# Second pass of a gated recurrence with slot memory: slot-product matmuls of neighbouring tile pairs in one run, the last tile in two halves

## The diff under test

From block 1 on, tiles 0 and 1 begin with their slot products (start=True) and end with the products ys x Wo; tiles 2 and 3 keep the old order. So the slot products that close tiles 2 and 3 of a block stand directly ahead of those that open tiles 0 and 1 of the next. In block 0 both runs of slot products come after all four tiles. In the last block tiles 2 and 3 also begin with the slot products, and tile 3 finishes its two halves of 512 columns one after the other, each with an addition and a store of its own.

```diff
-    for n in range(NPH):
-        out_ys(n, 0)
-        out_ys(n, 1)
-        if n == 0:
-            st_svw()
-            out_ys(n, 2)
-            pe.wait_ge(sem["se_svw"], 1)
-        out_slots(n, 0)
-        if n > 0:
-            out_ys(n, 2)
-        out_ys(n, 3)
-        out_slots(n, 1)
+    pe.wait_ge(sem["ld_Wo"], 16)
+    free_banks(0, 0)
+    out_ys(0, 0, True, False)
+    free_banks(0, 1)
+    out_ys(0, 1, True, False)
+    st_svw()
+    out_ys(0, 2, True, False)
+    free_banks(0, 3)
+    out_ys(0, 3, True, False)
+    out_slots(0, 0, False)
+    out_slots(0, 1, False)
+    for n in range(1, NPH):
+        free_banks(n, 0)
+        free_banks(n, 1)
+        out_slots(n, 0, True)
+        ys_landed(n)
+        out_ys(n, 0, False, True)
+        out_ys(n, 1, False, True)
+        free_banks(n, 2)
+        if n < NPH - 1:
+            out_ys(n, 2, True, False)
+            free_banks(n, 3)
+            out_ys(n, 3, True, False)
+            out_slots(n, 1, False)
+        else:
+            free_banks(n, 3)
+            out_slots(n, 1, True)
+            out_ys(n, 2, False, True)
+            out_ys_halves(n, 3)
...
+    def free_banks(n, i):
...
+        if n >= 1:
+            pe.wait_ge(sem["ve_add"], (n - 1) * TPT + i + 1)
...
+    def out_ys_halves(n, i):
+
+        for f in range(2):
+            for k in range(ND):
+                mm = pe.matmul(t.bank[2 * i + f], t.yo[n % NYB][:, k, i * 128:(i + 1) * 128],
+                               t.Wo[:, k, f * 512:(f + 1) * 512], start=False, stop=(k == ND - 1))
+            mm.then_inc(sem["pe_o"], 1)
...
+    for f in range(2):
+        ve.wait_ge(sem["pe_o"], NPH * TPT + f)
+        ve.tensor_add(t.xo[n % NXB][:, i, f * 512:(f + 1) * 512], t.bank[2 * i + f],
+                      t.xo[n % NXB][:, i, f * 512:(f + 1) * 512]).then_inc(sem["ve_add"], 1)
...
+    for f in range(2):
+        se.wait_ge(sem["ve_add"], NPH * TPT + f)
+        se.dma_start(out=t.o_out[ORDER[n] * TP + i * 128:ORDER[n] * TP + (i + 1) * 128,
+                                 f * 512:(f + 1) * 512],
+                     in_=t.xo[n % NXB][:, i, f * 512:(f + 1) * 512]).then_inc(sem["st_last"], 16)
```

More of the change, by code:

```diff
@@ L72 @@
     + [f"ld_xo{i}" for i in range(NXB)] + [f"ld_ys{i}" for i in range(NYB)]
-    + [f"st_o{i}" for i in range(NXB)]
+    + [f"st_o{i}" for i in range(NXB)] + ["st_last"]
     + ["pe_s0T", "pe_bh", "pe_xT", "pe_h", "pe_l", "pe_slot", "pe_aT", "pe_w", "pe_k", "pe_u",
@@ L167, in sync_program @@
     for i in range(NXB):
-        sy.wait_ge(sem[f"st_o{i}"], 64 * len(range(i, NPH, NXB)))
+        sy.wait_ge(sem[f"st_o{i}"], 64 * len(range(i, NPH, NXB)) - 16 * (i == (NPH - 1) % NXB))
+    sy.wait_ge(sem["st_last"], 32)
 def gpsimd_program(gp, t, sem):
@@ L548, in tensor_program @@
                         st_sv()
-    def out_ys(n, i):
+    def free_banks(n, i):
         if n == 0 and i == 0:
-            pe.wait_ge(sem["ld_Wo"], 16)
             pe.wait_ge(sem["se_s"], NPH * ND)
@@ L558, in out_ys, with ys_landed, out_slots @@
             pe.wait_ge(sem["se_svw"], 1)
-        if n == 1 and i == 0:
+        if n >= 1:
+            pe.wait_ge(sem["ve_add"], (n - 1) * TPT + i + 1)
+    def ys_landed(n):
+        if n == 1:
             pe.wait_ge(sem["ve_ys"], NPH * ND)
-        if n >= 2 and i == 0:
+        if n >= 2:
             pe.wait_ge(sem[f"ld_ys{n % NYB}"], 16 * len(range(n % NYB if n % NYB >= 2 else n % NYB + NYB,
                                                               n + 1, NYB)))
-        if n >= 1:
-            pe.wait_ge(sem["ve_add"], (n - 1) * TPT + i + 1)
+    def out_ys(n, i, first, last):
         for k in range(ND):
             for f in range(2):
-                pe.matmul(t.bank[2 * i + f], t.yo[n % NYB][:, k, i * 128:(i + 1) * 128],
-                          t.Wo[:, k, f * 512:(f + 1) * 512], start=(k == 0), stop=False)
-    def out_slots(n, a):
+                mm = pe.matmul(t.bank[2 * i + f], t.yo[n % NYB][:, k, i * 128:(i + 1) * 128],
+                               t.Wo[:, k, f * 512:(f + 1) * 512], start=(first and k == 0),
+                               stop=(last and k == ND - 1))
+        if last:
+            mm.then_inc(sem["pe_o"], 1)
+    def out_ys_halves(n, i):
+        for f in range(2):
+            for k in range(ND):
+                mm = pe.matmul(t.bank[2 * i + f], t.yo[n % NYB][:, k, i * 128:(i + 1) * 128],
+                               t.Wo[:, k, f * 512:(f + 1) * 512], start=False, stop=(k == ND - 1))
+            mm.then_inc(sem["pe_o"], 1)
+    def out_slots(n, a, first):
         q = ORDER[n]
@@ L577, in out_slots @@
                                t.svw[b * 64:(b + 1) * 64, f * 512:(f + 1) * 512],
-                               start=False, stop=True)
-                if f == 1:
+                               start=first, stop=not first)
+                if f == 1 and not first:
                     mm.then_inc(sem["pe_o"], 1)
-    for n in range(NPH):
-        out_ys(n, 0)
-        out_ys(n, 1)
-        if n == 0:
-            st_svw()
-            out_ys(n, 2)
-            pe.wait_ge(sem["se_svw"], 1)
-        out_slots(n, 0)
-        if n > 0:
-            out_ys(n, 2)
-        out_ys(n, 3)
-        out_slots(n, 1)
+    pe.wait_ge(sem["ld_Wo"], 16)
[27 more added lines that the diff above has]
+            out_ys_halves(n, 3)
 def vector_program(ve, t, sem):
@@ L874, in vector_program @@
             ve.wait_ge(sem["pe_o"], n * TPT + i + 1)
+            if n == NPH - 1 and i == TPT - 1:
+                break
             ve.tensor_add(t.xo[n % NXB][:, i, :], t.pair[i], t.xo[n % NXB][:, i, :]).then_inc(
                 sem["ve_add"], 1)
+    for f in range(2):
+        ve.wait_ge(sem["pe_o"], NPH * TPT + f)
+        ve.tensor_add(t.xo[n % NXB][:, i, f * 512:(f + 1) * 512], t.bank[2 * i + f],
+                      t.xo[n % NXB][:, i, f * 512:(f + 1) * 512]).then_inc(sem["ve_add"], 1)
 def scalar_program(se, t, sem, cfg):
```

## The program it belongs to

```python
xn = layernorm(x)                                    # 8 x 8192 x 1024
# recurrence branch
w, k = split(xn @ Wp + bp)[0:2];  u = xn @ Wu + bu
s = sigmoid(w) * (s * tanh(k) + u) + (1 - sigmoid(w)) * s      # scan over tokens, ys
attn = ys @ Wo + bo
# slot branch: 64 slots, 8 of them for each token
alpha = one_hot_topk_softmax(gelu([xn, slot_mean] @ w1 + b1) @ w2 ...)
S_new = gru(alpha.T @ xn / denom, S);  y = layernorm(S_new + attention(S_new))
ffn = (alpha @ (y @ wvp + bvp)) @ wo + bo
out = x + attn + ffn
```

## The kernel as it stood

| what | value |
|---|---|
| median of 3 runs | 1108.18 us |
| profiled execution, its time / its span | 1108.62 us / 1107.1 us |
| cores, spans in it | 1103.0 to 1107.1 us |
| PE busy, share of the span | 1076.9 us, 97% |
| output products, yo and ys (L568) | 576 + 448, mean 379 ns |
| slot products (L575) | 128, mean 381 ns |
| VectorE's final additions (L875) | 64, mean 1220 ns |

### One profiled run, no edit

The page is one execution under the profiler, slowest core; times in us unless marked ns, Lnnn a source line. Parts: engine busy times, 40 slices in busy tenths (PEclk is TensorE's granted clock), DMA queues, the critical chain, the costliest instruction groups (busy, mean ns, idle before and its releaser), DMA issues.

```text
span 1107.1 us, 15708 instructions; the slowest of 8 cores (1103.0 to 1107.1 us)
## 1 busy us (share of the span) xinstructions
PE 1076.9 (97%) x5509; PEld 483.4 (44%) x5509; DVE 642.3 (58%) x1130; ACT 457.0 (41%) x691; POOL 21.4 (2%) x41
## 2 busy tenths in 40 slices
PE   3999999999999999999999999999999999999997
PEld 1454443444444444444444444444444444444443
DVE  3776756677666766775767676747567323323323
ACT  4256473774684584555565563633233000000000
POOL 1010000000000000000000000000000000000000
PEclk9999999999999999999999999999999999999999
DMA  8992209413528427528050517385893999999995
GB/s 167 209 218 51 103 17 210 113 55 103 153 39 190 115 77 152 152 41 189 1 152 1 152 15 177 61 131 101 128 166 130 320 334 324 331 320 323 326 326 216
DMA packets 98423, 176.79 MB, mean 160 GB/s; under 512 B 62343, under 2 KB 66859, under 8 KB 92587
## 3 DMA queue, kind: packets, MB, share of 16 engines
q1 hardware_dynamic: 80907, 111.62, 36.0%
q0 software_dynamic: 8224, 30.63, 17.6%
q10 hardware_dynamic: 9216, 33.56, 7.4%
HBM read 143.49 MB, written 48.23 MB: 173 GB/s over the span
## 4 chain that ended last, share of the span: by engine, by line
PE 88%; DMA 6%; ACT 2%; DVEq 1%; DVE 1%; issue 1%; SPq 1%; ACTq 0%; POOLq 0%
PE ps L351 52%; PE ps L568 20%; PE ps L328 9%; DMA sb_wp<-wp_pk 3%; DMA sb_x_sl<-x 3%; PE ps L575 2%; PE ps L289 1%; ACT sb_xn_tm L904 1%; ACT L19 1%; PE ps L338 1%; PE ps L404 1%; SPq L113 0%; DVEq L684 0%; PE ps L370 0%; PE ps L485 0%
## 5 line engine op out<-in xcount | busy, mean ns | idle before, releaser
L351 PE MATMUL ps<-sb_xn_f,sb_wp 128*128 128x512 bf16 x3072 | 682.8, 380 | 4.5 <-DVE sb_b_sb L682 2.7
L351 PEld LDWEIGHTS ps<-sb_xn_f,sb_wp 128*128 128x128 bf16 x3072 | 298.5, 98 | 362.8 <-issue 11.9
L679 DVE SCALAR_TENSOR_TENSOR sb_a_sb<-sb_g_sb,sb_s_sb 128x512 f32<-128x512 f32 x128 | 88.6, 693 | 180.4 <-ACT sb_s_sb L944 175.3
L875 DVE TENSOR_TENSOR sb_xo<-ps,sb_xo 128x1024 f32<-128x1024 f32 x64 | 75.4, 1220 | 168.9 <-PE ps L575 168.9
L941 ACT ACTIVATE sb_g_sb<-ps,sb_cols 128x512 f32<-128x512 f32 x128 | 87.6, 685 | 193.0 <-PE ps L351 192.5
L689 DVE TENSOR_TENSOR_SCAN sb_ys<-sb_a_sb,sb_ys,sb_b_sb 128x512 bf16<-128x512 f32 x120 | 154.1, 1284 | 9.0
L944 ACT ACTIVATE sb_s_sb<-ps,sb_cols 128x512 f32<-128x512 f32 x128 | 87.5, 684 | 105.1 <-PE ps L351 104.4
L568 PE MATMUL ps<-sb_Wo,sb_yo 128*128 128x512 bf16 x576 | 127.4, 379 | 0.0
L19 ACT ACT_TABLE_LOAD x95 | 121.9, 1283 | 2.8 <-PEq L1054 1.1
L328 PE MATMUL ps<-sb_xn_f,sb_w1t 128*128 128x512 bf16 x512 | 120.9, 379 | 0.0
L605 DVE BATCH_NORM_STATS2 sb_cols<-sb_x_sl 128x6 f32<-128x512 f32 x128 | 81.1, 675 | 51.0 <-DMA sb_x_sl<-x 51.0
(11 more groups left out here) (149 smaller groups left out, 281.8 us busy)
## 6 DMA issues: line engine op xcount, KB each, us to landing
sb_x_sl<-x SPq DMA_DIRECT2D x32, 1024.0 KB, 9.8
sb_xo<-x SPq DMA_DIRECT2D x32, 1024.0 KB, 31.1
out<-sb_xo ACTq DMA_DIRECT2D x64, 512.0 KB, 10.7
ys_out<-sb_ys SPq DMA_DIRECT2D x14, 1024.0 KB, 11.8
sb_yo<-ys_out SPq DMA_DIRECT2D x9, 1024.0 KB, 34.7
sb_wp<-wp_pk POOLq DMA_DIRECT2D x8, 768.0 KB, 11.1
sb_cw<-Whh_pk POOLq DMA_DIRECT2D x6, 1024.0 KB, 17.2
sb_ys<-ys_out SPq DMA_DIRECT2D x5, 1024.0 KB, 40.3
```

The lines of the kernel that those rows point to most:

```text
L351: mm = pe.matmul(W[w_bank(g)], t.wp[:, j].rearrange("p (c k m) -> p c k m", c=3, k=ND)[:, c, k], t.xn_f[:, ph % 3, k, :], start=(k == 0), ...
L679: ve.scalar_tensor_tensor(t.a_sb, t.g_sb[:, j % 2, :], -2.0, t.s2_sb[:, j % 2, :], ALU.mult, ALU.mult)
L875: ve.tensor_add(t.xo[n % NXB][:, i, :], t.pair[i], t.xo[n % NXB][:, i, :]).then_inc(sem["ve_add"], 1)
```

## A guess before measuring

It took TensorE to set the second pass's pace; -3.1 (merged runs) + 2.2 (new wait) - 1.7 (additions) - 0.6 (last store) = -3.2 us, giving 1105.0 us, between 1103.5 and 1106.8.

## Timing with the edit

The kernel needs nearly the same time, 0.26% less.

The changed kernel takes 1105.49 us (median), the kernel before 1108.22 us in the same comparison: the ratio is 0.9974, 95% interval 0.9964 to 0.9984. In some executions the cores of one die run at a lower clock (one of the change's ten, at 1302.06 us); ratios, intervals and the medians of the experiments leave these out, and without it the change's median is 1105.43 us. The profiled execution of the change took 1105.72 us; its slowest core, core 1, has a span of 1104.2 us.

The account below looks back on a forecast made before the run.

Parts of the forecast that it names:

- merged runs of slot products: Second pass, TensorE: 32 runs of slot products become 16, each entry and exit costing about 0.2 us; 3.1 us saved.
- one new wait: After the second pass's first block: TensorE stands once, about 2.2 us, while VectorE makes two additions the next block needs.
- a shorter tail: After the last product: half an addition instead of two saves 1.7 us, and a halved last store about 0.6 us.
- the last store halves: End of the kernel: stores estimated at 1.25 us each, so halving the last saves about 0.6 us.
- The loads keep up with some 5 us in hand: Second pass, DMA queue: engines full until some 1087 us, but the last block's yo is ahead of its x.
- TensorE waiting for them would make it slower: Second pass: if loads can't follow, TensorE waits 6 us for yo blocks, giving 1111 us; chance of slower 0.05.
- The forecast of -3.2 us: Whole kernel: sum of -3.1 (runs), +2.2 (wait), -1.7 (additions) and -0.6 us (store).

## Looking back

### Why the prediction was right, and what it left out

The forecast was 1105.0 us, a saving from merged runs of slot products, less one new wait, plus a shorter tail; 1105.49 us came out. The main cause of the measured gain is the tail, the last tile in two halves: put alone into the old kernel it took that from 1108.53 to 1105.43 us. The merged runs, which the change is mostly about, gave nothing in the end: a kernel with them alone took 1108.83 us, ratio 0.9999 (0.9989 to 1.0008).

- *Each run of slot products less saves 0.2 us on TensorE's path, 3.1 us in all.* Right. A block takes 14.89 us where it took 15.10, 0.21 x 15 = 3.1 us. The cost comes from going between 128-row and 64-row products: with the slot products over all 128 rows the period of two tiles was 7.77 us, that of 36 products of 0.216 us and nothing more.
- *TensorE stands once for 2.2 us, because the first block's sums close together and the next block wants their banks at once.* Right in place and size: TensorE had nothing to do for 2.17 us on every core, until VectorE had added the first two tiles.
- *What the stand costs beyond itself.* This term was missing from the sum. On some cores the granted clock fell to its 1.2 GHz level after the stand, and the next 64 products took 15.67 us, where 13.99 us is the time at 2.4 GHz: 1.7 us more. The stand is equally long on all cores, but in the profiled execution of the change the clock fell behind it on one of eight, and in that of the kernel with merged runs alone on five. Since the time is that of the slowest core, few such cores suffice. With half of x's columns left out of the later loads, so that loads couldn't hide it, the stand cost 2.87 us between two medians (1105.85 with it, 1102.98 without), more than its own 2.17 less the 0.2 that one more run of slot products costs the kernel without it.
- *Two full additions after the last product become half a one, and the last store halves: 1.7 + 0.6 us.* The additions were right, 1.68 us; the store was sized too small, 0.98 us from the last addition's end to the end of the span (3.43 before, 2.45 after). Together 2.66 us, and 3.1 us in the medians where the tail alone was changed.
- *The loads keep up with some 5 us in hand; TensorE waiting for them would make it slower.* For the change this held: in the traced execution no core waited for a load in the second pass, and with 11 MB less to load it took 1105.85 us, no less. The reserve was too large. With block 0 put back in the old order and the stand gone, three cores waited 0.3 to 0.5 us for the last block's ys, which landed there 230.6 to 230.7 us after the first slot-value product (the 64-column products ahead of the second pass); the kernel before began on it after 232.7 us (core 3). By these times the reserve was some 2 us, an estimate across two executions.

Per core the sum is easy to see. From the first slot-value product to the end of the span:

| kernel | core | us | against before |
|---|---|---|---|
| before | 3 | 1107.1 - 853.38 = 253.7 | |
| before, with the new tail alone | 6 | 1104.2 - 853.11 = 251.1 | -2.6 |
| change without the new tail, clock holds | 0 | 1103.2 - 850.53 = 252.7 | -1.0 |
| change without the new tail, clock halves | 1 | 1105.4 - 851.03 = 254.4 | +0.7 |
| change, clock holds | 0 | 1100.1 - 849.94 = 250.2 | -3.5 |
| change, clock halves | 1 | 1104.2 - 852.35 = 251.9 | -1.8 |
| change with block 0 in the old order | 0 | 1097.8 - 849.55 = 248.3 | -5.4 |

The other cores of each execution agree with these rows within 0.7 us. The forecast of -3.2 us lay between the two rows of the change, and so did the measured -2.7. It fits partly by luck: the tail gave 0.4 us more than was summed, and the half clock took it back on the cores that decide. What decides besides is when a core begins the second pass: in the change between 848.9 and 853.8 us, in code that the change doesn't touch.

With the stand away, some 5 us less was to be had on all eight cores of the traced execution, but the median of the whole chip fell only to 1104.83 us. Why is open. Waits for loads were seen there, 0.5 us at most. In three of its five executions the slowest core is one with a mean clock of 0.998, without a stand in the second pass to lower it; a clock that falls in the first pass, as on core 2 of the change behind a wait of 2.02 us, would do that, but those three executions have no trace.

### What to carry to other kernels

Merging work of one shape saves the seams between shapes, but it also makes sums close together that closed in turn; where the next work reopens the same banks, look at the first and the last round by themselves, since fifteen savings of 0.2 us were lost here to one wait of 2.17 us and the lower clock behind it. Count a stand of the matrix engine on the slowest core with what the clock may cost after it. What follows the last product is worth the same as any other time on the path: splitting the last tile by columns gave 2.7 us here, nearly as much as the fifteen seams (3.1 us), and it cost no wait.

### What the runs showed of the hardware that was not expected

Equal stands of 2.17 us on eight cores were followed by the lower clock on some and not on others: one of eight, three of eight and five of eight in the three profiled executions that have the stand. Before it TensorE had run the same products, at a granted clock of 1.00, on all of them; what decides stays open. One fall cost 1.7 us in the products after it (15.67 against 13.99 us for 64), nearly as much as the stand.

The first pass shows the same. In the eight traces, from 30 us on, it has eight waits of TensorE of 2.00 to 2.63 us, on eight cores; four of them (2.00, 2.02, 2.23 and 2.38 us) were followed by the lower clock, and one such fall cost as much (16 products took 5.30 us, where they took 3.61 us behind an equal wait without a fall). None of the 87 waits of 1.0 to 1.99 us was followed by one.
